# Moving weight splits, context copies and value units within a two-attention decoder kernel

## The diff under test

In the cross-attention's odd steps, the low parts of the first two query pieces (`next_piece(1)` and `(2)`) go behind the last `lowest`; in step 0 the values' low part goes there too. The context's low parts go from GpSimd to VectorE, the second half with its ScalarE part to n = 1. The units start at n = 2 instead of 1 and end at n = 12 instead of 11. The copies of the context are issued at n = 14 instead of 16, with waits for the turned values and for the stored units; buffers change places so that the copies' targets are free then. The splits of the first weights are regrouped, and SP loads the first key weights early and the query weights behind the units.

```diff
-            v1 = [sb(early, f"v1{i}", [P, QB, P]) for i in range(2)]
+            v1_odd = sb(early, "v11", [P, QB, P])
...
+            v1 = [sb(early, "v10", [P, QB, P]), v1_odd]
...
-            c1T = [sb(late, f"c1T{h}", [P, NK, HT], F32R) for h in "hl"]
+            c1T_hi = sb(late, "c1Th", [P, NK, HT], F32R)
...
+            v_raw = [sb(late, f"v_raw{i}", [P, HB // 2, P]) for i in range(2)]
             pT2 = [[sb(late, f"pT2{h}{i}", [P, 2, 2, P], F32R) for h in "hl"] for i in range(2)]
-            v_raw = [sb(late, f"v_raw{i}", [P, HB // 2, P]) for i in range(2)]
             sb(late, "apart", [P, 480])
+            c1T = [c1T_hi, sb(late, "c1Tl", [P, NK, HT], F32R)]
...
-        units_early = {1: 0, 2: 2, 5: 6, 7: 9, 11: 14}
-        units_late = {1: 1, 2: 3, 3: 4, 4: 5, 5: 7, 6: 8, 7: 10, 8: 11, 9: 12, 10: 13, 11: 15}
-        pair_splits = {3: 1, 6: 2, 9: 3}
+        units_early = {2: 0, 3: 2, 6: 6, 9: 10, 12: 14}
+        units_late = {2: 1, 3: 3, 4: 4, 5: 5, 6: 7, 7: 8, 8: 9, 9: 11, 10: 12, 11: 13, 12: 15}
+        pair_splits = {4: 1, 7: 2, 10: 3}
+        splits_hi = {B - 4: [1], B - 2: [2, 3], B - 1: [4], B: [5]}
+        splits_lo = {B - 3: [1], B - 1: [2, 3], B: [4], B + 1: [5]}
...  SP
             load_pair(sp, 1)
+            load_k(sp, 1)
             for u in range(4 * GP):
...
-            load_kq(sp, 1)
+            load_q(sp, 1)
...  ScalarE, in the loop over n
                 if n == 0:
                     context_hi(0)
+                if n == 1:
+                    context_hi(1)
                     pair_hi(0)
-                    context_hi(1)
...
-                if n in (B - 4, B - 3, B - 2, B - 1, B):
-                    if n == B - 4:
-                        act.wait_ge(a1.proj, NPAIR * NQ)
-                    split_piece(1 + n - (B - 4), 2)
+                if n == B - 4:
+                    act.wait_ge(a1.proj, NPAIR * NQ)
+                for m in splits_hi.get(n, []):
+                    split_piece(m, 2)
...  GpSimd, in the loop over n
-                if n in (B - 3, B - 2, B - 1, B, B + 1):
-                    piece_rest(1 + n - (B - 3), NPROJ - 1)
-                if n == B:
-                    pool.wait_ge(a1.score, 2 * B)
+                for m in splits_lo.get(n, []):
+                    piece_rest(m, NPROJ - 1)
+                if n == B - 2:
+                    pool.wait_ge(a1.score, 2 * (B - QB))
                     pool.wait_ge(vg_mm, 4 * GP)
+                    pool.wait_ge(v_turn, NQ)
+                    for s in vg_kept:
+                        pool.wait_ge(s, 32 * 2 * GP)
                     for h in range(2):
                         nc.gpsimd.dma_start(c1T[h][:, :, :], ctx[1][h][:, :, :]).then_inc(ctx_kept, 16)
-                if n == 0:
-                    context_lo(0)
+                if n == 1:
                     pair_lo(0)
-                    context_lo(1)
...  GpSimd, step2
                 lowest(i, hf, 1)
-                next_piece(1)
                 remainder(i, hf, 2)
                 lowest(i, hf, 2)
-                next_piece(2)
                 remainder(i, hf, 3)
-                values_lo2(i, hf)
+                if not first:
+                    values_lo2(i, hf)
                 lowest(i, hf, 3)
                 remainder(i, hf, 4)
                 lowest(i, hf, 4)
                 if first:
                     power(2 * NT - 1)
-                next_piece(3)
-                next_piece(4)
+                    values_lo2(i, hf)
+                for n in range(1, NROPE):
+                    next_piece(n)
...  VectorE
+            def context_lo(c):
+                for k in range(NK):
+                    dve.wait_ge(ctx_hi, NK * c + k + 1)
+                    tt(ctx[c][1][:, k, :], ctx_raw[c][:, k, :], f32(ctx[c][0][:, k, :]), ALU.subtract).then_inc(ctx_lo, 1)
...  in the loop over n, behind rotate1 and ahead of positions, norm and statistics1
+                if n < 2:
+                    context_lo(n)
```

More of the change, by code:

```diff
@@ L332, in build, with load_k, load_q @@
         w_pieces = [pieces([wv[h], wk[h], wq[h]]) for h in range(2)]
+        def load_k(sp, w):
+            sp.dma_start(wk_raw[:, :, :], wk_in[w]).then_inc(wk_ld, 16)
+        def load_q(sp, w):
+            sp.dma_start(wq_raw[:, :, :], wq_in[w]).then_inc(wq_ld, 16)
         def load_kq(sp, w):
-            sp.dma_start(wk_raw[:, :, :], wk_in[w]).then_inc(wk_ld, 16)
-            sp.dma_start(wq_raw[:, :, :], wq_in[w]).then_inc(wq_ld, 16)
+            load_k(sp, w)
+            load_q(sp, w)
         def load_pair(sp, f):
@@ L1125, in fetch_rows @@
                                              bounds_check=MAXPOS - 1, oob_is_err=False).then_inc(row_ld[r], 16)
[L1127 to L1130, removed]
             def pair_lo(f):
```

## The computation

```python
def reference(x, ctx, pos, mask, Wq1, Wk1, Wv1, Wo1, Wq2, Wk2, Wv2, Wo2, qw, wscale, bias):
    x = x + attn(layernorm(x), Wq1, Wk1, Wv1, Wo1)      # 32 heads of 16, 8 key heads, causal, rope
    x = x + xattn(layernorm(x), ctx, Wq2, Wk2, Wv2, Wo2, pos, mask)   # below
    return x + ffn(layernorm(x), qw, wscale, bias)       # int8 rows times int8 weights

def xattn(query, ctx, Wq, Wk, Wv, Wo, pos, mask):        # 32 heads of 128, 8 key heads
    q, k, v = heads(query @ Wq), heads(ctx @ Wk), heads(ctx @ Wv)
    q, k = rope(q, pos), rope(k, pos)
    p = softmax(where(mask == 0, -1e9, q @ k.T / sqrt(128)))
    return join(p @ v) @ Wo
```

## The kernel as it stood

| | |
|---|---|
| median of 3 runs | 814.08 us (813.18 to 815.10) |
| profiled execution | 813.53 us |
| its span | 811.7 us |
| mean granted TensorE clock | 0.95 |
| PE busy | 721.3 us (89%) |
| POOL busy | 555.4 us (68%) |
| DVE busy | 573.4 us (71%) |
| ACT busy | 364.2 us (45%) |

### One profiled run, no edit

How to read it: one execution, slowest core, us unless ns; L and a number is a source line. 1 busy time by engine, 2 the same in 40 slices (tenths; PEclk the granted TensorE clock), 3 DMA queues, 4 the chain that set the end, 5 groups by cost and what they waited for, 6 DMA issues and landing times.

```text
span 811.7 us, 14287 instructions
## 1 busy us (share of the span) xinstructions
PE 721.3 (89%) x5152; PEld 593.9 (73%) x5152; DVE 573.4 (71%) x904; ACT 364.2 (45%) x930; POOL 555.4 (68%) x505
## 2 busy tenths in 40 slices
PE   5488999987795899989989998998998998999594
PEld 5488999976674677777868877877777777887461
DVE  6646554557665667868768786686786876878987
ACT  4647766667323334434443342442443444334322
POOL 3787373678445867777696796787777869667336
PEclk9889999999997899999999999999999999999686
DMA  9102020031322120110101102012011010000002
GB/s 341 57 27 66 27 66 27 27 111 33 117 79 90 54 78 14 52 40 37 65 13 65 63 2 78 13 52 78 13 52 54 25 63 13 13 23 5 1 25 79
DMA packets 21970, 43.34 MB, mean 53 GB/s; under 512 B 2096, under 2 KB 10416, under 8 KB 19632
## 3 DMA queue, kind: packets, MB, share of 16 engines
q1 hardware_dynamic: 20496, 39.76, 14.5%
q0 software_dynamic: 1440, 3.15, 1.4%
HBM read 34.51 MB, written 6.29 MB: 50 GB/s over the span
## 4 chain that ended last, share of the span: by engine, by line
PE 51%; POOL 19%; DVE 16%; issue 10%; DMA 3%; ACT 2%; SPq 0%; POOLq 0%; DVEq 0%; ACTq 0%
PE bank L420 13%; PE bank L422 12%; PE bank L421 12%; PE bank L624 5%; POOL q2l_sb L1060 4%; POOL rot_sb L1199 3%; POOL wql_sb L1060 2%; POOL rest_sb L1060 2%; PE both L657 2%; POOL xn_sb L1060 2%; POOL rope_s_sb L1060 1%; PE bank L542 1%; DVE mx_sb L1532 1%; DVE s_sb L1529 1%; DVE xn_sb L1330 1%
## 5 line engine op out<-in xcount | busy, mean ns | idle before, releaser
L420 PE MATMUL bank<-xTh_sb,wqh_sb 128*128 128x512 f32 (+1 forms) x320 | 124.5, 389 | 0.0
L422 PE MATMUL bank<-xTh_sb,wql_sb 128*128 128x512 f32 (+1 forms) x320 | 120.1, 375 | 0.0
L421 PE MATMUL bank<-xTl_sb,wqh_sb 128*128 128x512 f32 (+1 forms) x320 | 120.1, 375 | 0.0
L420 PE MATMUL bank<-woh_sb,o2h_sb 128*128 128x512 f32 x256 | 104.4, 408 | 2.1 <-DVE o2l_sb L1438 2.1
L421 PE MATMUL bank<-wol_sb,o2h_sb 128*128 128x512 f32 x256 | 102.2, 399 | 0.0
L422 PE MATMUL bank<-woh_sb,o2l_sb 128*128 128x512 f32 x256 | 102.2, 399 | 0.0
L1444 DVE TENSOR_TENSOR x_sb<-x_sb,bank 128x512 f32<-128x512 f32 x64 | 43.9, 686 | 49.2 <-PE bank L422 48.7
L420 PEld LDWEIGHTS bank<-xTh_sb,wqh_sb 128*128 128x128 f32 x320 | 60.7, 190 | 11.9
L422 PEld LDWEIGHTS bank<-xTh_sb,wql_sb 128*128 128x128 f32 x320 | 60.7, 190 | 11.8
L624 PE MATMUL bank<-k2h_sb,q2h_sb 128*128 128x64 bf16 x256 | 47.0, 198 | 23.9 <-POOL q2l_sb L1060 23.9
L421 PEld LDWEIGHTS bank<-xTl_sb,wqh_sb 128*128 128x128 f32 x320 | 60.8, 190 | 10.0
(11 more groups left out here) (223 smaller groups left out, 2470.2 us busy)
## 6 DMA issues: line engine op xcount, KB each, us to landing
wq_raw_sb<-wq SPq DMA_DIRECT2D x9, 1024.0 KB, 5.2
wo_raw_sb<-wo SPq DMA_DIRECT2D x8, 1024.0 KB, 4.8
v_store<-stage_sb SPq DMA_DIRECT2D x32, 128.0 KB, 1.9
v_raw_sb<-v_store SPq DMA_DIRECT2D x16, 256.0 KB, 2.7
wk_raw_sb<-wk SPq DMA_DIRECT2D x9, 256.0 KB, 2.7
x_sb<-x SPq DMA_DIRECT2D x8, 256.0 KB, 7.1
ctx_raw_sb<-ctxT SPq DMA_DIRECT2D x2, 1024.0 KB, 12.1
wq_raw_sb<-wv SPq DMA_DIRECT2D x8, 256.0 KB, 6.1
```

The source lines that it names most:

```text
L420: nc.tensor.matmul(o, lhs[0], rhs[0], start=first, stop=False)
L421: nc.tensor.matmul(o, lhs[0], rhs[1], start=False, stop=False)
L422: return nc.tensor.matmul(o, lhs[1], rhs[0], start=False, stop=last)
```

## A guess before measuring

TensorE's first score matmul waiting for GpSimd's lowest query parts (eight times, 23.9 us) was taken as the bound; 14.4 + 3.0 + 0 + 0.9 = 18.3 off 813.53 gave 795 us, range 789 to 803.

## Measured

Change in run time: -1.5%.

The changed kernel takes 801.4 us (median, 800.49 to 802.13) against 813.69 of the kernel before in the same session: ratio 0.985, interval 0.983 to 0.986. That is 12.3 us less, where 18.3 were forecast; the time lies inside the range and 6.4 above the forecast. The profiled spans are 799.5 and 811.7.

What follows compares the result with a forecast made beforehand.

Steps and rivals of the forecast that it cites:

- Steps 1 to 13, the pieces moved behind: Cross-attention steps: two pieces leave GpSimd's query chain, so TensorE's score waits go: −14.4 us (bounds −8.4 and 15.3).
- The rival of half the wait: Odd steps: the chain keeps half the wait, gaining 8.4 instead of 14.4, near 801 us; chance 0.11.
- Where it goes next: GpSimd behind the scores' start: four pieces, 5.0 us, fit partly into idle time and make nobody wait.
- The clock: Steps: the two half-rate stretches behind the 2.3 us waits go too, −3.0 us (bounds 0 and −3.0).
- five like waits that drew none: Steps: the same wait at five other steps drew no half-rate stretch, so what draws them is uncertain.
- Batches 0 to 2: Self-attention start: unit 0 starts at 57, so batch 3 starts at 69.2 instead of 67.03, +2.2 us.
- batches 3 to 11: Self-attention: TensorE busy throughout with 12 units before and after, so no change, 0 us.
- The fourth rival: VectorE's moved subtractions are all held up beside GpSimd; the passage ends 3 us later, 798 us; chance 0.08.
- Batch 12 gets the two units ... +2.2: Batch 12: two units, 5.66 us, hide a 2.73 us rope-row wait and some 0.7 of a half-rate stretch: +2.2 us.
- The passage: Between the attentions: earlier context copies remove TensorE's 4.18 us wait, used up by the 4.4 delay: booked 0 (+3 to −2).
- Step 0: Cross-attention's first step: the values' low part, 1.72 us, leaves the longest wait's chain: −0.9 us (0.5 to 1.7).
- The fifth rival: Batches: unit 0 comes so late that they lose more than the steps gain, 814 us and more; chance 0.03.

Runs made afterwards that it cites:

- the run with both edits: Changed kernel with rope rows 2 and 3 fetched in batch 11 and contexts' and first pair's low parts back on GpSimd in batch 0: 795.42 us, 0.979.
- the run with the low parts on VectorE alone: Kernel before plus new step order and early context copies, then contexts' low parts moved to VectorE, units still from batch 1: 792.45 us, ratio 0.975.
- Without the late rows: Changed kernel with rope rows 2 and 3 fetched in batch 11 instead of 12, ahead of the query weights' load: 797.65 us, ratio 0.982.
- the rows there as well: The run with the low parts on VectorE alone, plus rope rows 0 to 3 fetched in batch 11, key and query weights' load behind them: 791.27 us, 0.973.

## Afterwards

### Why the prediction was right in its direction and 6 us too low

**Steps 1 to 13, the pieces moved behind: right.** The step said that the wait is the pieces' own time and goes with them. The steps alone give 0.976, with one piece half the wait is back, and the stretch from step 0's scores to the end lost 17.1 of the 17.4. The rival of half the wait has no support: that the measured 801.4 lies at its 801 is chance. The forecast placed the last rotation at 353.6 with a bound of its own; it is held up more than before (1.43 against 0.74), and the chain ends 0.13 ahead of need. So the term came out, but with no cushion: one piece of 1.3 put back showed as a wait of 1.13 to 1.16.

**Where it goes next: right.** The pieces cost 5.46 instead of 5.0 and were taken from idle time. Turns of TensorE wait 5.6 in all for the normalisation, 5.9 before.

**The clock: right in the steps.** Both half-rate stretches are gone, and with one piece (pauses of 1.15) none came. The prediction's five like waits that drew none are four, and the 1.24 of step 1. What draws the stretches stays open: in batch 7 a pause of 1.75 us was followed by full rate in the changed kernel, and a pause of 1.80 in the run with both edits by this window (same columns as above):

```profile
121.00:124.00 3.00, 3.00 (x17) 3.00 (x16) 0.00 (x0) 0.00 (x0) 2.92 (x4) 0.51 0.00 0
```

**Batches 0 to 2: right; batches 3 to 11: 1.4 too low.** Unit 0 was put at 57 and started at 56.68; VectorE's four context pieces were taken at 1.1 each and took 0.97, and 0.63 where GpSimd was idle. Those two numbers, and the 1.16 each beside GpSimd's instruction of 2.87 in the run with the low parts on VectorE alone, agree with the Trainium skill's GPSIMD Engine Reference, "8. Key points", by which GpSimd contends with VectorE instructions that have two SBUF inputs. The fourth rival, all pieces held up as long as 1.84, has no support. Batch 3 came 1.2 later instead of 2.2, but four runs that do the same work there took 40.54 to 41.57 to it instead of 40.42, so the 1.0 less is in part chance. Batches 3 to 11 gave 1.4 away that the forecast had at 0, some 0.9 of it in short waits (0.65 twice instead of once, 0.22), where the units now stand in other batches.

**"Batch 12 gets the two units ... +2.2": this step failed.** Its sum counted the units, and it hid in them the wait for rows that the trace of before showed. Without the late rows the stretch takes 19.47 where the sum gave 19.85, so the sum for the units came out; what it lacked were 5.0 us of rows 2 and 3. With them batch 14 came at 198.66, 9.5 late, outside the 2.4 to 7.4 that the prediction allowed and past the 197 that it named as a sign of being wrong. Two things make them late, and the forecast had costed both at nothing. The fetches stand behind a power that waits for VectorE's statistics of batch 12, and two units more in that batch push those back: the first of the two was issued 8.6 us after batch 12's start before (180.06) and 11.4 after (185.63). And "the query weights' load goes behind the last unit, one batch later" was looked at only for when the load is needed, not for what is in the queues beside it. The load did not come late: the rows beside it did. The trace of before held the sign: its wait of 2.73 for rows was rows 0 and 1 beside the same load: their fetches were issued at 169.45 and 171.01, the load at 171.03, and they took 4.4 and 6.3 to land. GpSimd's and SP's timelines of before, and its DMA issues from 169 to 179:

```profile
171.01 1.03 POOL L1123 DMA_INDIRECT rot_sb<-rope,pos_u_sb  x1 [0.30 <-issue]
...
180.06 1.08 POOL L1123 DMA_INDIRECT rot_sb<-rope,pos_u_sb  x1 [0.18 <-issue]
...
171.03 0.45 SPq L336 DMA_DIRECT2D wq_raw_sb<-wq  x1
...
wq_raw_sb<-wq SPq DMA_DIRECT2D x1, 1024.0 KB, 6.1
...
rot_sb<-rope,pos_u_sb POOLq DMA_INDIRECT x2, 5.3
```

So the collision was not removed, it was moved a batch on: the two units fill batch 12, where rows 0 and 1 were waited for, and the load now meets rows 2 and 3, for which batch 13 has no unit to fill the wait.

**The passage: right in its parts, short in its sum.** The copies are out of the way, and −4.6 in this stretch (5.1 forecast, with step 0's 0.9) is the 4.18 and the 0.9 less some 0.5. It was to be used up by a delay of 4.4; the delay was 9.5. What the passage gained cancelled its like of the delay, as forecast, and the remaining 4.9 went on to step 0.

**Step 0: right.** The long wait shrank from 8.64 to 7.75, 0.9.

The fifth rival had the right idea, each microsecond late in the batches is lost in full, at the wrong place: it looked at unit 0, whose delay was in the forecast, and most of the loss beyond the forecast came from the rows.

### What to carry to other kernels

When an edit moves a large load, look not only at when its data are needed but at which small transfers are in flight at its new time: a small fetch that somebody waits for belongs ahead of it, in issue time and not only in program order. Split a change that has two halves: here one half alone was worth 2.4% and the other alone cost 0.7%, which the sum of both hid. A piece of work that can be done any time within a step goes behind the chain that is late, and its price there is read from the idle time ahead of the next instruction on that engine.

### What the runs showed of the hardware

Over all these runs a gathered fetch of rope rows lands in 2.6 to 3.1 us with no large load issued near it (3.3 and 3.7 once each), and in 4.0 to 6.9 with a 1 MB load issued on another queue within 1.6 us of it (5.6 and 5.1 in the changed kernel); with the load held back all eight landed in at most 3.0. The Trainium skill's DMA: Bandwidth & Descriptors, "Queues, rings and completion order", says that each DMA engine takes turns between the queues that have work for it, a packet at a time; the landings of before (4.4 and 6.3 beside the load) and after agree with it.

Half-rate stretches of some 3 to 3.5 us behind a pause of TensorE come and go at the same place in kernels that do the same work there (batch 7: 0.51 with both edits and 1.00 in the changed kernel; batch 3 to 4: 0.64 with the rows there as well and 1.00 with the low parts on VectorE alone). By half of their length they are worth up to some 1.7 us each, as much as some of the differences that these runs were to tell.

VectorE's operations on 8 columns take about 1.0 to 1.2 us beside GpSimd's operations on 512 or 1024 (0.97 above, 1.19 in the earlier trace rows) and 0.17 with GpSimd idle.
